# A two-layer cross-interaction tower: corrections to the weights built on chip, quarter-interleaved embedding tiles, products with one PSUM operand

**Profile.** One profiled execution on the slowest core, in us unless ns is written; L12 is line 12 of the kernel. 1 busy time (PEld: TensorE's weight loads), 2 busy tenths in 40 slices (PEclk: granted clock), 3 DMA queues, 4 the chain that ended last, 5 costly groups with the idle time before them and its releaser, 6 DMA issues.

```text
span 285.7 us, 5670 instructions
## 1 busy us (share of the span) xinstructions
PE 220.9 (77%) x2332; PEld 187.4 (66%) x2332; DVE 147.2 (52%) x217; ACT 170.3 (60%) x363; POOL 166.1 (58%) x133
## 2 busy tenths in 40 slices
PE   2999970894857372799949996894999399859996
PEld 2433410884847272798839995783999288749995
DVE  2872403579182326999914039992220789803001
ACT  2366662899943000399997129999630699977002
POOL 4777877788797306898777779887777000000000
PEclk9999995597886857599998999997799989969999
DMA  6999984655422530000000000000000000000000
GB/s 167 279 260 278 281 230 103 150 182 133 124 105 96 153 120 25 9 0 12 12 15 16 14 14 0 7 7 14 12 15 14 2 0 0 0 0 0 0 0 0
DMA packets 29857, 20.33 MB, mean 71 GB/s; under 512 B 4449, under 2 KB 28641, under 8 KB 29362
## 3 DMA queue, kind: packets, MB, share of 16 engines
q1 hardware_dynamic: 25746, 18.03, 22.2%
q0 software_dynamic: 4096, 2.11, 4.4%
HBM read 11.74 MB, written 8.39 MB: 70 GB/s over the span
## 4 chain that ended last, share of the span: by engine, by line
POOL 43%; SPq 16%; issue 12%; PE 12%; DMA 8%; ACT 7%; DVE 2%; POOLq 0%
POOL emb L340 42%; SPq L268 8%; DMA corrS<-cross_scratch_quarter 5%; PE pair L628 3%; PE acc L676 3%; SPq L296 2%; SPq L291 2%; ACT T L385 2%; SPq L280 2%; SPq L243 2%; DMA emb<-tbl_in,idx 2%; POOL VS L348 2%; ACT E L360 1%; PE acc L688 1%; ACT T L387 1%
## 5 line engine op out<-in xcount | busy, mean ns | idle before, releaser
L340 POOL DMA_INDIRECT emb<-tbl_in,idx x128 | 161.5, 1262 | 41.1 <-issue 38.5
L628 PE MATMUL pair<-E,z 128*128 128x128 f32 x512 | 75.8, 309 | 36.9 <-ACT T L388 19.4
L628 PEld LDWEIGHTS pair<-E,z 128*128 128x128 f32 x512 | 69.4, 218 | 41.7 <-issue 24.5
L360 ACT COPY E<-ET 32x256 f32<-32x256 f32 x60 | 40.2, 670 | 45.8 <-DVE ET L495 45.2
L385 ACT COPY T<-sg 64x128 f32<-64x128 f32 x128 | 49.1, 384 | 13.9 <-PE sg L639 8.2
L505 DVE TENSOR_TENSOR z<-ET 128x256 f32<-128x256 f32 x64 | 39.9, 670 | 0.2
L517 DVE COPY T<-pair 64x256 f32<-64x256 f32 x32 | 18.9, 591 | 39.8 <-PE sg L639 28.5
L676 PE MATMUL acc<-T,VX 128*128 128x128 f32 x256 | 33.2, 293 | 6.9 <-DVE VX L482 6.9
L676 PEld LDWEIGHTS acc<-T,VX 128*128 128x128 f32 x256 | 32.1, 208 | 7.7 <-DVE VX L482 7.1
L509 DVE TENSOR_TENSOR z<-ET 128x512 f32<-128x512 f32 x32 | 35.5, 1110 | 0.0
L494 DVE STREAM_TRANSPOSE ET<-emb 128x256 f32<-128x256 f32 x16 | 6.8, 427 | 46.1 <-DMA emb<-tbl_in,idx 46.0
(11 more groups left out here) (87 smaller groups left out, 196.8 us busy)
## 6 DMA issues: line engine op xcount, KB each, us to landing
cross_scratch<-T SPq DMA_DIRECT2D x8, 512.0 KB, 5.7
w<-L_rec_W_in SPq DMA_DIRECT2D x8, 256.0 KB, 5.5
emb<-tbl_in,idx POOLq DMA_INDIRECT x128, 2.7
cross_scratch<-T SPq DMA_DIRECT2D x8, 256.0 KB, 5.5
corrX<-cross_scratch SPq DMA_DIRECT2D x4, 512.0 KB
cross_scratch_quarter<-corrX SPq DMA_DIRECT2D x4, 256.0 KB, 3.5
cross_scratch_quarter<-corrX SPq DMA_DIRECT2D x8, 128.0 KB, 3.3
corrX<-cross_scratch SPq DMA_DIRECT2D x4, 256.0 KB
```

The lines of the kernel that those rows point to most:

```text
L340: pool.indirect_dma_start(out=emb[:, t % EMB_RING, f * D:(f + 1) * D], out_offset=None, in_=tables[f][:, :], in_offset=bass.IndirectOffset ...
L360: nc.scalar.copy(view(E, ring * UB * Q * F + q * F, [[Q * F, UB], [QTR, 4], [1, QTR]], (lo, hi)), view(ET, u * UB, [[1, UB], [EXT * BB, 4] ...
L628: last = nc.tensor.matmul(pair_ps[s][c][0:PAIRS, b * Q * F:(b + 1) * Q * F], z[:, ring, bb, s * PAIRS:(s + 1) * PAIRS], E[:, ring, bb, :], ...
```

**Starting point.**

| | before |
|---|---|
| median of 3 timed runs | 285.8 us (283.52 to 286.24) |
| the profiled execution, its span | 285.7 us |
| TensorE matmul, busy | 220.9 us, 77% |
| TensorE weight load, busy | 187.4 us, 66% |
| VectorE, busy | 147.2 us, 52% |
| ScalarE, busy | 170.3 us, 60% |
| GpSimd, busy | 166.1 us, 58% |
| HBM read and written | 11.74 MB and 8.39 MB |

**Task.**

```python
def _L0_rec_ref(inputs, W0, W1):
    b, n, k = inputs.shape
    x = inputs
    res = []
    for W in (W0, W1):
        prev = x.shape[1]
        z = jnp.einsum('bhd,bmd->bhmd', inputs, x).reshape(b, n * prev, k)
        x = jnp.einsum('bpd,pj->bjd', z, W)
        res.append(x)
    return jnp.sum(jnp.concatenate(res, axis=1), axis=-1)

e = jnp.stack([tbl_0[ids[:, 0]], ..., tbl_31[ids[:, 31]]], axis=1)
z = _L0_rec_ref(e, L0_rec_W0, L0_rec_W1)
h = jnp.concatenate([z, dense_ctx], axis=1)
h = jnp.maximum(h @ W_top1 + b_top1, 0.0)
h = jnp.maximum(h @ W_top2 + b_top2, 0.0)
return h @ W_top3
```

**Change tried.**

- The scratch in HBM goes. The symmetrised W0 (S) is the moving operand of TensorE's cross products (`across` in 32 half-bank matmuls, `within` in 32 quarter ones), ScalarE copies these to DX and DO, VectorE adds pairs of them into KX, KO and KS (with one operand at each of two strides), and TensorE adds them to the weights in PSUM by 64 multiplications with the identity.
- All four embedding tiles have a slot of their own, and GpSimd has nothing but gathers. ET is in the order block, field; ScalarE copies a unit of it to PSUM, and each product on VectorE reads one operand there.
- A chunk is two blocks: its X, own and square moments lie in one PSUM bank and leave in one copy of 512 columns (three of four on ScalarE, one on VectorE). Each X matmul has 64 moving columns in place of 128, and the own-half moments have matmuls of their own with 64 weight columns.
- The contraction has 32 matmuls with VX, 16 with VO and 32 with half the partitions (VSG), reading T at a stride of 16 elements.

The diff, cut to its core (`...` marks what is left out):

```diff
...
-            load_half(1)
-            load_quarter(0)
-            load_quarter(1)
-            load_quarter(2)
-            load_quarter(3)
...
-            def correct_x(s, which):
-                dve.wait_ge(corrX_loaded[s], 16 * LOADS_HALF)
-                v = VX[:, s, :, :]
-                nc.vector.tensor_tensor(v, v, corrX[:, s, which, :, :], ALU.add).then_inc(v_x, 1)
-                dve.wait_ge(v_x, 2 * s + which + 1)
...
-            def products(u, ring, s):
-                o, zo = u * UB, ring * UB * 2 * PAIRS + s * PAIRS
-                for v in range(2):
-                    eo = (2 * s + v) * EXT * BB + o
-                    nc.vector.tensor_tensor(view(z, zo + v * QPAIRS, [[2 * PAIRS, UB], [QTR, ROT], [1, QTR]]),
-                                            view(ET, eo, [[1, UB], [0, ROT], [BB, QTR]]),
-                                            view(ET, eo + BB, [[1, UB], [BB, ROT], [BB, QTR]]), ALU.mult)
-                eo = 2 * s * EXT * BB + o
-                nc.vector.tensor_tensor(view(z, zo + OWN, [[2 * PAIRS, UB], [QTR, QTR], [1, QTR]]),
-                                        view(ET, eo, [[1, UB], [BB, QTR], [0, QTR]]),
-                                        view(ET, eo + EXT * BB, [[1, UB], [0, QTR], [BB, QTR]]), ALU.mult)\
-                  .then_inc(z_ready[s], 1)
...
-            def form_pairs(ring, c):
-                for b in range(GB):
-                    bb = c * GB + b
-                    for s in range(2):
-                        last = nc.tensor.matmul(pair_ps[s][c][0:PAIRS, b * Q * F:(b + 1) * Q * F],
-                                                z[:, ring, bb, s * PAIRS:(s + 1) * PAIRS], E[:, ring, bb, :],
-                                                start=True, stop=True)
-                return last
...
+            def prepare(unit):
+                t, u, ring = unit // UNITS, unit % UNITS, unit % 2
+                et = (t % 2) * BB * F + u * UB * F
+                act.wait_ge(et_ready, t + 1)
+                if unit >= 2:
+                    act.wait_ge(z_ready, unit - 1)
+                for at, n in ((0, QTR), (QTR, ROT)):
+                    last = nc.scalar.copy(view(et_ps[ring], at, [[SLOTS, UB], [EXT, 4], [1, n]]),
+                                          view(ET, et, [[F, UB], [QTR, 4], [1, n]]))
+                last.then_inc(etps_ready, 1)
+                if unit >= 2:
+                    act.wait_ge(formed, CHUNKS * (unit - 1))
+                for i in range(Q):
+                    lo, hi = i * D, (i + 1) * D
+                    nc.scalar.copy(view(E, ring * UB * Q * F + i * F, [[Q * F, UB], [1, F]], (lo, hi)),
+                                   view(ET, et, [[F, UB], [1, F]], (lo, hi)))
+                nc.scalar.activation(z[:, ring, :, 2 * P:2 * P + F], view(ET, et, [[F, UB], [1, F]]), ACT.Square).then_inc(e_ready, 1)
+            def empty(unit):
+                for c in range(ACT_CHUNKS):
+                    n = unit * CHUNKS + c
+                    act.wait_ge(formed, n + 1)
+                    nc.scalar.copy(T[:, n % (BB // CB), :], form_ps[n % FORM_BANKS][:, :]).then_inc(t_act, 1)
...
+            def corrections_x(s):
+                w, o = HALF * HALF, HALF
+                for r in range(1, ROT + 1):
+                    n = QTR - r if r < ROT else ROT
+                    nc.vector.tensor_tensor(view(KX, s * P * HALF + (r - 1) * QTR * HALF, [[F * HALF, 2], [HALF, n], [1, HALF]]),
+                                            view(DX, s * HALF * w + r * o, [[QTR * (w + o), 2], [w + o, n], [1, HALF]]),
+                                            view(DX, s * HALF * w + r * w, [[QTR * (w + o), 2], [w + o, n], [1, HALF]]), ALU.add)
...
+                nc.vector.tensor_tensor(view(KX, s * P * HALF + 2 * F * HALF, [[QTR * HALF, QTR], [HALF, QTR], [1, HALF]]),
+                                        view(DX, s * HALF * w + QTR * o, [[w, QTR], [o, QTR], [1, HALF]]),
+                                        view(DX, s * HALF * w + QTR * w, [[o, QTR], [w, QTR], [1, HALF]]), ALU.add)\
+                  .then_inc(k_ready, 1)
...
+            def transpose(t):
+                to = (t % 2) * BB * F
+                if t >= 2:
+                    dve.wait_ge(formed, CHUNKS * UNITS * (t - 1))
+                for g in range(4):
+                    dve.wait_ge(gathered[t][g], 16 * QTR)
+                    last = nc.vector.transpose(view(ET, to + g * QTR, [[1, QTR], [F, BB]]),
+                                               emb[:, t, g * QTR * D:(g + 1) * QTR * D])
...
+            def products(unit):
+                t, u, ring = unit // UNITS, unit % UNITS, unit % 2
+                et, to, ps = (t % 2) * BB * F + u * UB * F, ring * UB * ZC, et_ps[ring]
+                dve.wait_ge(etps_ready, unit + 1)
+                if unit >= 2:
+                    dve.wait_ge(formed, CHUNKS * (unit - 1))
+                for s in range(2):
+                    for v in range(2):
+                        g = 2 * s + v
+                        nc.vector.tensor_tensor(view(z, to + s * P + v * F, [[ZC, UB], [QTR, ROT], [1, QTR]]),
+                                                view(ET, et + g * QTR, [[F, UB], [0, ROT], [1, QTR]]),
+                                                view(ps, g * EXT + 1, [[SLOTS, UB], [1, ROT], [1, QTR]]), ALU.mult)
+                    last = nc.vector.tensor_tensor(view(z, to + s * P + 2 * F, [[ZC, UB], [QTR, QTR], [1, QTR]]),
+                                                   view(ET, et + s * HALF, [[F, UB], [1, QTR], [0, QTR]]),
+                                                   view(ps, (2 * s + 1) * EXT, [[SLOTS, UB], [0, QTR], [1, QTR]]), ALU.mult)
+                last.then_inc(z_ready, 1)
+            def empty(unit):
+                n = unit * CHUNKS + CHUNKS - 1
+                dve.wait_ge(formed, n + 1)
+                nc.vector.tensor_copy(T[:, n % (BB // CB), :], form_ps[n % FORM_BANKS][:, :]).then_inc(t_dve, 1)
...
+            dve.wait_ge(setup_act, N_DO)
+            corrections_x(0)
+            dve.wait_ge(setup_act, N_D1)
+            corrections_own()
+            dve.wait_ge(setup_act, N_VX)
+            corrections_x(1)
+            corrections_squares()
+            for t in range(TILES):
+                first = t * UNITS
+                transpose(t)
+                products(first)
+                products(first + 1)
+                empty(first)
+                products(first + 2)
+                empty(first + 1)
+                products(first + 3)
+                empty(first + 2)
+                empty(first + 3)
...
+            def across(s):
+                for n in range(8):
+                    ps = setup_bank((N_D0, N_D1)[s] + n)
+                    if n % 2 == 0:
+                        pe.wait_ge(w1_loaded[4 * s + n // 2], 16)
+                    for i in range(2):
+                        last = nc.tensor.matmul(ps[:, i * 256:(i + 1) * 256], w1[:, s * HALF + 2 * n + i, :],
+                                                view(S, s * BANK + (1 - s) * HALF, [[F, HALF], [1, HALF]]), start=True, stop=True)
+                    last.then_inc(setup_mm, 1)
...
+            def weights_x(s, n):
+                ps = setup_bank(N_VX + s * WPB + n)
+                nc.tensor.matmul(ps[:, :], w0pair[:, s, :], w1_fields((1 - s) * HALF + n * WPB), start=True, stop=False,
+                                 skip_group_check=True)
+                for i in range(WPB):
+                    last = nc.tensor.matmul(ps[:, i * C:(i + 1) * C], KX[:, s, :, n * WPB + i], ident[:, :], start=False,
+                                            stop=True, skip_group_check=True)
+                last.then_inc(setup_mm, 1)
...
+            def form(unit):
+                t, u, ring = unit // UNITS, unit % UNITS, unit % 2
+                pe.wait_ge(e_ready, unit + 1)
+                pe.wait_ge(z_ready, unit + 1)
+                for c in range(CHUNKS):
+                    n = unit * CHUNKS + c
+                    old = n - FORM_BANKS
+                    if old < 0:
+                        pe.wait_ge(setup_act, N_SETUP)
+                    elif old % CHUNKS < ACT_CHUNKS:
+                        pe.wait_ge(t_act, act_emptied(old))
                     else:
+                        pe.wait_ge(t_dve, old // CHUNKS + 1)
+                    ps = form_ps[n % FORM_BANKS]
+                    def fields(b, half):
+                        return view(E, (ring * UB + b) * Q * F + half * HALF, [[F, Q], [1, HALF]])
+                    for i in range(CB):
+                        b = c * CB + i
+                        for s in range(2):
+                            at = (X0 + s) * P + i * Q * HALF
+                            nc.tensor.matmul(ps[:, at:at + Q * HALF], z[:, ring, b, s * P:(s + 1) * P], fields(b, 1 - s),
+                                             start=True, stop=True)
+                    for i in range(CB):
+                        b = c * CB + i
```

(179 more changed lines are left out.)

525 lines of the change are left out of this document (133 added, 392 removed).

**Predicted.** TensorE was taken to bound the steady state and the weight setup the start: 66 us to the first block, 41 for the first tile, 3 x 51 for the others, 8 for the last perceptron: 268 us, range 249 to 284.

**After the run.** New time over old: 1.578, so slower.

The changed kernel takes 446.6 us (median of 4 runs, 446.3 to 458.1) where the kernel before takes 284.7 us in the same comparison: the ratio is 1.578, with a 95% interval from 1.570 to 1.586. It is slower by 162 us. The run of 458.1 us had a lower granted clock (0.712) than the other three (0.739 to 0.747) and isn't part of the ratio.

A forecast was written before the change was run, and what follows sets the result against it.

The forecast's parts named there:

- A tile's blocks: Forming of a tile on TensorE: 32 x (2 x 0.24 + 0.14) = 20 us, plus about 4 us for the own moments.
- The contraction: Contraction of each tile on TensorE: claimed to stay at 15 to 19 us.
- The forecast's strongest danger: In every tile: narrow matmuls, strided weight loads and strided moments cost 5 us more than counted, giving 288 us.
- the first block: End of the setup: the first block starts at 66 us instead of 51.
- The cross products and the banks of weights: TensorE setup: 32 half banks (14 us), 32 small products (8) and 16 banks of weights (14).
- the 64 multiplications with the identity: TensorE setup before the first block: 64 identity multiplications counted at 15 us.
- The own-half matmuls: Forming of each tile: the own moments add about 4 us.
- ScalarE's waits: In the tiles: lighter copies and products take these waits away; no separate size given.
- X matmuls with half the columns: Forming: expected no cheaper, as a weight load grows from 137 to 190 ns between 64 and 128 columns.
- The preparation ahead of a tile: Start of each tile: 4 us of preparation standing behind the last contraction.
- the wait for corrected weights: First tile's contraction: this wait should go with the store and reload of corrections; second tile had started only at 124.4 us.

**Why the prediction was wrong.**

The forecast was 268 us, faster, with a range from 249 to 284; the kernel took 446.6 us.

**The main cause: the forming ran at half the clock.** The forecast priced every matmul by rows at full clock of the kernel before, and took that clock for granted. That is the step that failed. The trace of the kernel before already had the other level: its mean granted clock was 0.880, and it fell to half behind waits of 4 us and came back within some 6 us of work. The changed kernel forms X moments with 64 moving columns behind 128 weight columns, and in the first tile's forming TensorE was busy for 49.26 of 49.40 us at a granted clock of 0.51. A tile's blocks took 49.8 us, not 24. With X matmuls that stream 128 neighbouring columns in place of 64 in groups of 16, and the same count of instructions, the mean clock went from 0.747 to 0.946 and the kernel from 446.6 to 379.8 us. With the 64 columns kept and half the weight columns, the clock rose to 0.93 as well and the kernel took 341.3 us. A wait of 4 us ahead of a tile is followed by the lower clock in each of these kernels. With X matmuls of 128 columns, or with half the weight columns, it is back some 3 to 6 us into the work. In the changed kernel it never rose while the X matmuls ran: each rise came in the contraction, or in the perceptron's second layer and the short wait behind it. The perceptron's first layer, which stands between blocks, pays too: its four groups took 7.5 us in the second tile instead of 4.1. The Trainium skill, in "TensorE: Matmul & The Clock Gate", What's actually happening, says that activity releases the lower clock and that idleness restores it. The trace agrees on the two levels and on the fall after a wait, but a TensorE that the profile shows as busy for 49.26 of 49.40 us stayed at the lower one.

**The second cause: strided reads at full clock.** The contraction was forecast at 15 to 19 us a tile and took 28.4. T is now read at a stride of 16 elements. With the same contraction on neighbouring columns, 32 matmul instructions went from 7.15 to 3.74 us, which is what they took in the kernel before, and the kernel from 446.6 to 398.5 us. With both this and the wider X the kernel took 322.7 us, so these two causes hold 124 of the 162 us. The forecast's strongest danger was narrow matmuls, strided weight loads and strided moments together, at 5 us a tile; its 288 us lay outside the forecast's own range. The strided moments alone cost up to 13 us a tile (28.4 us against 14.7 in the run with both) and the strided weight loads 9 us of setup. The Trainium skill, in "SBUF — State Buffer", Door 1: The DMA port swizzle, says that consecutive accesses have full bandwidth in SBUF when they fall into the same 16-byte line, and that each one that crosses to a new line pays. At a stride of 64 bytes each element has a line of its own, and the trace agrees with a factor of 1.9 at 2.4 GHz and shows none at 1.2 GHz.

**The setup.** The forecast put the first block at 66 us; it came at 76.5. The cross products and the banks of weights took 38 us, where 36 were forecast; the 64 multiplications with the identity, whose weights are read at the same stride, took 25 us and not 15. With neighbouring columns (on top of the wider X and the neighbouring columns of T) four of the first of them took 0.89 us in place of 1.63, the first block came at 67.2 us and the kernel gained 9.4 us.

**The own-half matmuls.** They were given 4 us a tile. Without them (again on top of the wider X and the neighbouring columns of T) the kernel went from 322.7 to 298.0 us, 6.2 us a tile. With 124, 9 and 25 us the whole loss is accounted for: 446.6 less these is 289 us, about the time of the kernel before; that the last two add up was not run.

**ScalarE's waits.** The forecast lay 17 us below the kernel before, and the causes above only lead back to that kernel's time. A part of the rest are waits that the forecast took as gone. TensorE waited for ScalarE's copies out of PSUM for 19.4 us before the X matmuls of the kernel before, and still for 12.2 us in the changed one: 1.86, 1.28 and 0.97 us in each of the last three tiles, right behind the three layers of the perceptron. There ScalarE's program has the activation of the layer ahead of the copies that empty the banks. What another order would give was not tried.

**What was right.** X matmuls with half the columns are no cheaper, because the weight load of 128 columns sets their pace: at full clock the eight instructions of a chunk take 1.03 us with 64 columns and 1.08 with 128, and with half the weight columns a chunk fell from 1.77 to 1.21 us. The preparation ahead of a tile costs the 4 us that were forecast (3.75 to 4.08 us of idle TensorE). And the wait for corrected weights went. But its gain was spent at once: even in the run with the wider X and the neighbouring columns of T the second tile starts at 126.9 us against 124.4, since the setup on TensorE now holds the first block back by 25 us. The reload of corrections through HBM had cost the first tile a wait; the work in its place costs as much.

**What stays open.** The half of the third tile's forming from 294.5 us on ran at full clock in the changed kernel, with the same matmuls; so did the second half of the second tile (186 to 202 us) in the run that changed only the contraction's reads. Both stand behind the perceptron's second layer, where the clock had risen. But in the second and fourth tile of the changed kernel, with the same order, the clock rose there too (1.00 from 196.6 to 199.8 us in the second) and fell back within two chunks. Why it held in two of them was not tried.

**What to carry to other kernels.**

Don't price a matmul below the load of its weights. Cutting the moving columns from 128 to 64 behind 128 weight columns saved 0.06 us a chunk at full clock (1.77 against 1.83), and it cost the clock: most chunks took 3.11 us at 64 columns and 1.83 at 128. Don't price new matmul shapes by rows at full clock without a second sum at the lower clock as a rival. And lay out what TensorE reads, moving or weights, so that neighbouring columns are neighbours in memory; a layout that makes one PSUM copy cheaper (ScalarE was busy for 22% of the span and VectorE for 17%) can nearly double the price of each later read on the engine that sets the end.

**What was not expected of the hardware.**

- More work made the kernel faster: 128 moving columns in place of 64 in 256 X matmuls (512 instructions) took 67 us off.
- A stride of 16 elements (in T) costs a matmul of 128 columns nothing at a granted clock of 0.50 (0.23 us strided, 0.22 us contiguous) and a factor of 1.9 at full clock (7.15 against 3.74 us for 32).
- With the same stride a weight load of 128 columns takes 307 ns, and 192 ns without, at full clock.
- A VectorE product of 512 elements a partition took 681 ns, where it took 1110 ns before, and one of 256 elements 416 ns in place of 670. One operand moved to PSUM and the order of ET changed in the same step (neighbouring fields, where they were 32 elements apart); which of the two did it was not tried. ScalarE's copy of 512 neighbouring columns took 594 ns, less than the 648 ns of 256 strided ones before. TensorE, at 91% of the span, set the end all the same.
